# Residual and bias enter the accumulation bank through the identity; the norm's statistics are read from the bank

## The chip, the cores and the metric

One Trainium2 chip. The program runs on 8 cores, each on its own 4 of the 32 sequences (256 tokens), with no exchange between cores. The metric is the device time of the slowest core in microseconds (us). Engines: PE is TensorE (matmuls; PEld are its weight loads), DVE is VectorE, ACT is ScalarE, POOL is GpSimd, SP is SyncE, which issues the DMAs.

## The reference, cut to what matters

Two layers of cross-attention and feed-forward with residuals, on x of 32 x 64 tokens x 128 features, context of 32 x 64 x 96, 16 heads of 64. `_layernorm` has no gain and no shift: (x - m) / sqrt(v + eps) over the last axis.

```python
x = x + _L0_xattn_ref(_layernorm(x, axis=-1), ctx_768, L0_xattn_Wq, L0_xattn_Wk, L0_xattn_Wv, L0_xattn_Wo, L0_xattn_bo)
x = x + _L0_ffn_ref(_layernorm(x, axis=-1), L0_ffn_W1, L0_ffn_b1, L0_ffn_W2, L0_ffn_b2)
x = x + _L1_xattn_ref(_layernorm(x, axis=-1), ctx_768, L1_xattn_Wq, L1_xattn_Wk, L1_xattn_Wv, L1_xattn_Wo, L1_xattn_bo)
x = x + _L1_ffn_ref(_layernorm(x, axis=-1), L1_ffn_Wg, L1_ffn_bg, L1_ffn_We, L1_ffn_be)
```

Attention ends in `out @ Wo + bo`, with out of 1024 features. The first feed-forward ends in `gelu(...) @ W2.T + b2`, with 512 hidden features and weights made ternary. The second one mixes 8 experts by the two largest values of a softmax gate. Everything is fp32.

## The kernel before

**Tiles.** A core's 256 tokens are two tiles (t = 0 and 1) of 128 tokens on 128 partitions, two sequences each. The residual stream has four versions, x_res[0] (the input) to x_res[3]; x_res[1] is after the first attention, x_res[2] after the first feed-forward, x_res[3] after the second attention. The last feed-forward adds x_res[3] by itself.

**Where a residual version is made.** The attention's output projection is the job `mix(l, t)`: eight fp32 matmuls of 128 x 128 into one PSUM bank, in two halves of four (i = 0 and 1, L328). The first feed-forward's second product is `down(t)`: four such matmuls (L348). One fp32 matmul of the code is two MATMUL records in the trace, so mix is x16 and down x8. When the bank is filled, DVE runs `add_residual(n, t)`: it adds the bank and x_bias[n-1] (the residual before plus the bias, made long before by POOL in `add_bias`, L643) into x_res[n] (L746), which frees the bank. Then `moments(n, t)`: the statistics of the 128 features (L706), their aggregate (L708) and variance + eps (L710). POOL raises this to the power -1/2 (`inverse_root`, L635); then DVE subtracts the mean and scales (`normed`, L720). For n = 3, `centred` (L715) only subtracts the mean and doesn't wait for POOL; the scale is applied later, in the gate's logits and in the gates. PE turns the result (`turn_normed`, L264), and the next products follow.

**Order.** Each engine has one program, written out by hand in order. PE's is the list at the end of its block, and `JOBS` repeats it. A job takes bank number (its place in JOBS) modulo 8. `begin` waits until the job 8 places earlier is emptied; `filled` and `emptied` are the waits on a job's bank being written and moved out. `WAITING` names three jobs before which PE runs filler matmuls on constants (`keep_busy`, L228). PE's order around the change is heads_out(0,0), keys(1,0), mix(0,0), turn_probs(0,1), keys(1,1), heads_out(0,1), turn_normed(1,0), keys(1,2), up(0), mix(0,1), down(0), keys(1,3), values(1,0), turn_normed(1,1), values(1,1), up(1), turn_normed(2,0), values(1,2), queries(1,0,0), down(1), queries(1,0,1), scores(1,0,0), turn_normed(2,1), scores(1,0,1) and so on. DVE's is in the same spirit: add_residual(2,1) and normed(2,1) stand directly ahead of the second layer's softmax, `shift(1,0,0)` (row maxima L727, subtraction L730) and `sums` (L737, L740).

**The end.** After mix(1,1), DVE does add_residual(3,1) and centred(3,1), then the gates of tile 0 (L800 to L821). PE does the experts' products (L360), logits of tile 1 (L354), the turned gates (L366) and the final sums (L378, L380). POOL's `combine(0)` (L650, L656, L659, L661) weights and adds four experts of tile 0 meanwhile; ACT weights the other four (`gated`, L558). DVE's gates of tile 1 end in gate_rs (L817), for which ACT's gated(1, ·) and DVE's combine(1) wait.

**A product with the identity that is there already.** `start_sum(0)` (L370) puts x_res[3] of tile 0 into the bank of the final sum with the identity as one operand:

```python
pe.matmul(begin("sum", t)[:, 0:D], ident[:, :], x_res[3][:, t, :], start=True, stop=False)
```

Of the kernel before, what the change touches and what calls it, by code (L numbers as in the profile page):

```python
# [7 lines left out]
def xattn_ffn_two_layers(nc, x, ctxT, wq, wk, wv, wo, bo, w1, b1, w2, b2, wg, bg, we, be, out):  # L8
# [9 lines left out]
    ALU, ACT, AX = mybir.AluOpType, mybir.ActivationFunctionType, mybir.AxisListType  # L18

    T, P, D = x.shape  # L20
# [7 lines left out]
    HP = INNER // P  # L28
# [3 lines left out]
    FC = F // P  # L32
# [11 lines left out]
    with es:  # L44
# [10 lines left out]
        ident = sb("ident", [P, P])  # L55
# [28 lines left out]
        ln_st = sb("ln_st", [P, 4, T, 6])  # L84
# [84 lines left out]
        def filled(engine, *name):  # L169

            engine.wait_ge(bank_filled, NUMBER[name] + 1)
            return bank[bank_no(*name)]

        def emptied(engine, *name):

            if name[0] == "y" and name[2] == 1:
                engine.wait_ge(gated_ready[name[1]], EH)
            else:
                engine.wait_ge(bank_free[bank_no(*name)], NUMBER[name] // BANKS + 1)

        def free(*name):
            return bank_free[bank_no(*name)]
# [34 lines left out]
        def _(pe):  # L217
# [13 lines left out]
            def begin(*name):  # L231

                if NUMBER[name] >= BANKS:
                    emptied(pe, *JOBS[NUMBER[name] - BANKS])
                keep_busy(bank[bank_no(*name)], WAITING.get(name, 0))
                return bank[bank_no(*name)]
# [63 lines left out]
            def heads_out(l, t, turn):  # L300
# [9 lines left out]
                for n in range(HALF):  # L310
                    for b in range(PB):
                        for i in range(2):
# [5 lines left out]
                            if turn == 1 and n == HALF - 1 and b == PB - 1:  # L318
                                finish(last, "o", l, t, i)

            def mix(l, t, i):

                dst = begin("mix", l, t) if i == 0 else bank[bank_no("mix", l, t)]
                if i == 0:
                    pe.wait_ge(ld_o[l], 16)
                emptied(pe, "o", l, t, i)
                for j in range(i * HALF, (i + 1) * HALF):
                    last = pe.matmul(dst[:, 0:D], oT[t][:, j, :], wo_sb[l][:, j, :], start=(j == 0), stop=(j == HP - 1))  # L328
                if i == 1:
                    finish(last, "mix", l, t)  # L330

# [9 lines left out]

            def down(t):
                dst = begin("down", t)
                emptied(pe, "up", t)
                if t == 0:
                    pe.wait_ge(tern_ready[1], 4)
                for c in range(FC):
                    last = pe.matmul(dst[:, 0:D], hT[:, t, c, :], w2T[:, c, :], start=(c == 0), stop=(c == FC - 1))  # L348
                finish(last, "down", t)

            def logits(t):
# [349 lines left out]

        @block.vector
        def _(dve):
            def moments(n, t):
                step = 2 * n
                dve.bn_stats(ln_st[:, n, t, :], x_res[n][:, t, :]).then_inc(ln_step[t], 1)  # L706
                dve.wait_ge(ln_step[t], step + 1)
                dve.bn_aggr(ln_mv[:, n, t, :], ln_st[:, n, t, :]).then_inc(ln_step[t], 1)  # L708
                dve.wait_ge(ln_step[t], step + 2)
                dve.tensor_scalar(ln_ve[:, n, t:t + 1], ln_mv[:, n, t, 1:2], EPS, None, ALU.add).then_inc(ln_var[t], 1)  # L710
# [30 lines left out]

            def add_residual(n, t):
                name = SUMS[n] + (t,)
                dve.wait_ge(res_ready[t], n)
                src = filled(dve, *name)
                dve.tensor_tensor(x_res[n][:, t, :], src[:, 0:D], x_bias[n - 1][:, t, :], ALU.add).then_inc(free(*name), 1)  # L746
                emptied(dve, *name)
                moments(n, t)

            def thresholds():  # L750

# [95 lines left out]
            dve.memset(ones[:, :], 1.0).then_inc(ones_ready, 1)  # L847
            for t in range(T):
                dve.wait_ge(ld_x[t], 16)
                moments(0, t)  # L850
            normed(0, 0)
            normed(0, 1)
            for i, (w, ready) in enumerate(((w1_in[:, :], ld_w1), (w2_in[:, :, :].rearrange("p c d -> p (c d)"), ld_w2))):
# [116 lines left out]
```

## Time and profile before

| | us |
|---|---|
| device time, median of 3 runs (lowest, highest) | 83.15 (82.82, 83.7) |
| span of the profiled execution, slowest core (core 5) | 81.0 |
| device time of the profiled execution by itself | not listed apart from the three |
| spans of all 8 cores | 77.2 to 81.0 |
| PE busy, share of the span | 70.1 (87%) |
| DVE busy | 45.0 (56%) |
| ACT busy | 37.1 (46%) |
| POOL busy | 21.5 (27%) |
| HBM read / written by this core | 5.16 MB / 0.13 MB |

The span is from the first to the last instruction of one core; the median of the runs stands 2.15 us above it. The loads are over by about 27 us. In a chain or a timeline the first column is the start and the second the duration, both in us. In the chain of waits a matmul group's duration is the time it adds to the chain; in a timeline it is from the first start to the last end, which overlaps the next group by some 0.16 us.

### The profile page before, as it was taken

What the parts mean: (1) busy time and instruction counts of PE and PEld (TensorE: products, weight loads), DVE (VectorE), ACT (ScalarE), POOL (GpSimd) and SP (SyncE); (2) the same over time, 40 slices, a digit from 0 to 9 for tenths busy, and PEclk for the clock granted to TensorE, in tenths of its full rate; (3) what the DMA queues carried; (4) which work ended last, traced back from release to release, by engine and by line L of the source; (5) the groups of instructions that cost most, each with busy time, mean ns of one, the idle gap of its engine ahead of it and who ended that gap; (6) DMA issues with size and microseconds to landing.
All of it is one profiled execution on the core that took longest, in us unless ns stands there. A gap on an engine that the chain in (4) does not pass through costs nothing.

```text
span 81.0 us, 2062 instructions; the slowest of 8 cores (77.2 to 81.0 us)
## 1 busy us (share of the span) xinstructions
PE 70.1 (87%) x821; PEld 51.6 (64%) x821; DVE 45.0 (56%) x140; ACT 37.1 (46%) x79; POOL 21.5 (27%) x42
## 2 busy tenths in 40 slices
PE   5769899999873697999999999689689999999880
PEld 2157479959332384989995359577438897945460
DVE  0053007199999929042305630699999625287970
ACT  6002330352375379452752475578264803146530
POOL 5013000079992500731003410400410002026700
PEclk9999999999999999999999999999999999999998
DMA  0589975799983000000000000000000000000002
GB/s 20 178 73 209 311 193 99 210 270 249 275 310 142 18 8 0 0 0 8 0 0 4 0 0 0 8 0 4 0 8 0 0 8 0 0 0 0 0 0 65
DMA packets 3144, 5.41 MB, mean 67 GB/s; under 512 B 760, under 2 KB 1760, under 8 KB 3136
## 3 DMA queue, kind: packets, MB, share of 16 engines
q1 hardware_dynamic: 3136, 5.29, 24.8%
q8 instruction: 6, 0.10, 0.5%
q14 instruction: 2, 0.02, 0.1%
HBM read 5.16 MB, written 0.13 MB: 65 GB/s over the span
## 4 chain that ended last, share of the span: by engine, by line
PE 53%; DVE 20%; DMA 8%; issue 6%; ACT 4%; POOL 3%; SPq 2%; DVEq 0%; ACTq 0%
PE bank L328 9%; PE bank L246 8%; DMA wk_sb<-in_L_xattn_Wk 8%; PE bank L315 7%; PE bank L257 6%; PE bank L273 5%; PE bank L297 4%; DVE row_max L727 4%; DVE row_sum L737 3%; DVE probs L730 3%; DVE probs L525 3%; POOL probs L525 3%; PE bank L338 2%; PE bank L348 2%; PE bank L360 2%
## 5 line engine op out<-in xcount | busy, mean ns | idle before, releaser
L246 PE MATMUL bank<-cT,wk_sb 96*128 96x256 f32 x32 | 12.0, 519 | 1.4 <-DMA wk_sb<-in_L_xattn_Wk 1.4
L635 POOL TENSOR_TENSOR ln_rs<-ln_ve,neg_half 128x1 f32<-128x1 f32 x8 | 4.4, 551 | 31.6 <-DVE ln_ve L710 31.6
L246 PEld LDWEIGHTS bank<-cT,wk_sb 96*128 96x128 f32 x32 | 7.7, 262 | 4.2 <-issue 2.2
L273 PEld LDWEIGHTS bank<-xnT,wq_sb 128*128 128x128 f32 x64 | 9.1, 223 | 1.2 <-issue 0.8
L273 PE MATMUL bank<-xnT,wq_sb 128*128 128x128 f32 x64 | 9.6, 309 | 0.0
L479 ACT ACTIVATE kT<-bank 128x512 f32<-128x512 f32 x7 | 4.2, 597 | 10.2 <-PE bank L246 10.1
L328 PE MATMUL bank<-wo_sb,oT 128*128 128x128 f32 x64 | 8.2, 279 | 0.8 <-ACT oT L479 0.8
L315 PEld LDWEIGHTS bank<-pT,v 64*64 64x64 f32 x256 | 7.8, 135 | 1.5 <-issue 1.4
L257 PE MATMUL bank<-wv_sb,cT 96*64 96x512 f32 x32 | 8.6, 618 | 0.0
L328 PEld LDWEIGHTS bank<-wo_sb,oT 128*128 128x128 f32 x64 | 7.5, 192 | 1.5 <-issue 1.5
L315 PE MATMUL bank<-pT,v 64*64 64x64 f32 x256 | 8.3, 219 | 0.0
L479 ACT ACTIVATE qT<-bank 128x512 f32<-128x512 f32 x8 | 4.7, 593 | 7.1 <-PE bank L273 7.1
L746 DVE TENSOR_TENSOR x_res<-bank,x_bias 128x128 f32<-128x128 f32 x6 | 1.7, 290 | 10.7 <-PE bank L328 7.9
L297 PE MATMUL bank<-ident,probs 128*128 128x128 f32 x32 | 4.9, 279 | 3.1 <-POOL probs L525 2.4
L479 ACT ACTIVATE pT<-bank 128x512 f32<-128x512 f32 x8 | 4.7, 596 | 5.3 <-PE bank L297 5.2
L287 PEld LDWEIGHTS bank<-kT,qT 64*64 64x64 f32 x256 | 4.4, 134 | 3.3 <-issue 3.0
L297 PEld LDWEIGHTS bank<-ident,probs 128*128 128x128 f32 x32 | 3.4, 141 | 4.7 <-issue 4.6
L287 PE MATMUL bank<-kT,qT 64*64 64x64 f32 x256 | 5.3, 223 | 1.1 <-ACT qT L479 1.1
L525 POOL TENSOR_TENSOR probs<-probs,row_inv 128x512 f32<-128x512 f32 x3 | 3.1, 1042 | 11.8 <-DVE row_inv L740 11.8
L534 ACT ACTIVATE probs<-probs 128x512 f32<-128x512 f32 x8 | 4.9, 627 | 2.9 <-DVE probs L730 2.9
L737 DVE TENSOR_REDUCE row_sum<-probs 128x8 f32<-128x512 f32 x8 | 5.4, 675 | 1.5 <-ACT probs L534 1.5
L730 DVE TENSOR_TENSOR probs<-bank,row_max 128x256 f32<-128x256 f32 x16 | 5.9, 409 | 0.0
(92 smaller groups left out, 103.7 us busy)
## 6 DMA issues: line engine op xcount, KB each, us to landing
wq_sb<-in_L_xattn_Wq SPq DMA_DIRECT2D x2, 512.0 KB, 10.4
wo_sb<-in_L_xattn_Wo SPq DMA_DIRECT2D x2, 512.0 KB, 10.9
wv_sb<-in_L_xattn_Wv SPq DMA_DIRECT2D x2, 384.0 KB, 11.0
w_in<-in_L_ffn_W SPq DMA_DIRECT2D x2, 256.0 KB, 9.3
we_sb<-in_L_ffn_We SPq DMA_DIRECT2D x1, 512.0 KB, 12.3
wk_sb<-in_L_xattn_Wk SPq DMA_DIRECT2D x2, 192.0 KB, 4.9
wk_sb<-in_L_xattn_Wk SPq DMA_DIRECT2D x1, 384.0 KB, 11.1
x_res<-in_x SPq DMA_DIRECT2D x2, 64.0 KB, 3.2
```

The source lines that it names most:

```text
L246: last = pe.matmul(dst[:, n * TOKENS:(n + 1) * TOKENS], wk_sb[l][:, j * P:(j + 1) * P], cT[:, :], start=True, stop=True)
L257: last = pe.matmul(dst[p * NK:(p + 1) * NK, :].rearrange("k (j d) -> k j d", j=HP), cT[:, b * NK:(b + 1) * NK], w[:, p, :, :], start=True, ...
L273: last = pe.matmul(dst[:, n * P:(n + 1) * P], wq_sb[l][:, j * P:(j + 1) * P], xnT[2 * l][:, t, :], start=True, stop=True)
L287: last = pe.matmul(dst[p][b * NQ:(b + 1) * NQ, n * NK:(n + 1) * NK], qT[t][p * DH:(p + 1) * DH, j, b * NQ:(b + 1) * NQ], kT[l][p * DH:(p + ...
L297: last = pe.transpose(dst[:, n * P:(n + 1) * P], probs[t][:, i * HALF + n, :, :], ident[:, :])
L315: last = pe.matmul(dst[i][p * DH:(p + 1) * DH, n * P + q:n * P + q + NQ], v[l][p * NK:(p + 1) * NK, t * PB + b, j, :], pT[t][p * NK:(p + 1 ...
L328: last = pe.matmul(dst[:, 0:D], oT[t][:, j, :], wo_sb[l][:, j, :], start=(j == 0), stop=(j == HP - 1))
L479: engine.activation(dst, src, ACT.Copy).then_inc(free(*name), 1)
L525: engine.tensor_tensor(e, e, r.unsqueeze(2).to_broadcast([P, 2 * HALF, NK]), ALU.mult).then_inc(probs_ready[i][t], 1)
L534: act.activation(e, e, ACT.Exp, scale=SCALE).then_inc(exp_ready[t], 1)
L730: dve.tensor_tensor(probs[t][:, i * HALF:(i + 1) * HALF, p, :], src[p], row_max[:, l, t, i, p, :].unsqueeze(2).to_broadcast([P, HALF, NK]) ...
L737: dve.tensor_reduce(row_sum[:, l, t, heads, :].rearrange("p j a -> p (j a)"), half_probs(l, t, i), axis=AX.X, op=ALU.add).then_inc(sum_rea ...
```

## The change

Each of the six jobs mix(0,t), down(t) and mix(1,t) now begins with one more fp32 matmul, with the identity as one operand and x_bias as the other (`start_residual`), which opens the accumulation; the products that follow add to it. PE waits there for x_bias (`res_ready`). DVE no longer adds: it reads the statistics from the bank (`moments` with the bank as its input), does the aggregate and the variance, and then copies the bank to x_res, which frees the bank. x_res is still what `normed` and `centred` read.

```diff
+            def start_residual(n, t, dst):
+                pe.wait_ge(res_ready[t], n)
+                pe.matmul(dst[:, 0:D], ident[:, :], x_bias[n - 1][:, t, :], start=True, stop=False)
+
             def mix(l, t, i):
 
                 dst = begin("mix", l, t) if i == 0 else bank[bank_no("mix", l, t)]
                 if i == 0:
+                    start_residual(2 * l + 1, t, dst)
                     pe.wait_ge(ld_o[l], 16)
                 emptied(pe, "o", l, t, i)
                 for j in range(i * HALF, (i + 1) * HALF):
-                    last = pe.matmul(dst[:, 0:D], oT[t][:, j, :], wo_sb[l][:, j, :], start=(j == 0), stop=(j == HP - 1))
+                    last = pe.matmul(dst[:, 0:D], oT[t][:, j, :], wo_sb[l][:, j, :], start=False, stop=(j == HP - 1))
...
             def down(t):
                 dst = begin("down", t)
+                start_residual(2, t, dst)
                 emptied(pe, "up", t)
...
-            def moments(n, t):
+            def moments(n, t, rows):
                 step = 2 * n
-                dve.bn_stats(ln_st[:, n, t, :], x_res[n][:, t, :]).then_inc(ln_step[t], 1)
+                dve.bn_stats(ln_st[:, n, t, :], rows).then_inc(ln_step[t], 1)
...
             def add_residual(n, t):
                 name = SUMS[n] + (t,)
-                dve.wait_ge(res_ready[t], n)
-                src = filled(dve, *name)
-                dve.tensor_tensor(x_res[n][:, t, :], src[:, 0:D], x_bias[n - 1][:, t, :], ALU.add).then_inc(free(*name), 1)
+                src = filled(dve, *name)[:, 0:D]
+                moments(n, t, src)
+                dve.tensor_copy(x_res[n][:, t, :], src).then_inc(free(*name), 1)
                 emptied(dve, *name)
-                moments(n, t)
```

On PE, at down(1), between the two halves of queries(1,0) (with the waits; - is before, + is now):

```order
 L273 MATMUL bank<-xnT,wq_sb 128x128 [waits bank_free4,ld_q1,bank_free6]
 L273 MATMUL bank<-xnT,wq_sb 128x128 x3
-L348 MATMUL bank<-w2T,hT 128x128 [waits bank_free3,bank_free7]
-L348 MATMUL bank<-w2T,hT 128x128 x3
+L323 MATMUL bank<-x_bias,ident 128x128 [waits res_ready1,bank_free7]
+L354 MATMUL bank<-w2T,hT 128x128 [waits bank_free3]
+L354 MATMUL bank<-w2T,hT 128x128 x3
 L273 MATMUL bank<-xnT,wq_sb 128x128 [waits bank_free4,bank_free0]
 L273 MATMUL bank<-xnT,wq_sb 128x128 x3
```

One matmul (L323) stands ahead of the job's own four; it takes over the wait for the free bank, beside a wait for x_bias. It is the same at mix(0,0), mix(0,1), down(0), mix(1,0) and mix(1,1), there ahead of the wait for the heads' output.

On DVE, from the residual to the norm of tile 1 after down(1), before:

```order
L746 TENSOR_TENSOR x_res<-bank,x_bias 128x128 [waits bank_filled,res_ready1]
L706 BN_STATS ln_st<-x_res 128x6 [waits bank_free7]
L708 BN_AGGR ln_mv<-ln_st 128x2 [waits ln_step1]
L710 TENSOR_SCALAR ln_ve<-ln_mv 128x1 [waits ln_step1]
L720 TENSOR_SCALAR xn<-x_res,ln_mv,ln_rs 128x128 [waits ln_rstd1]
```

and now:

```order
L712 BN_STATS ln_st<-bank 128x6 [waits bank_filled]
L714 BN_AGGR ln_mv<-ln_st 128x2 [waits ln_step1]
L716 TENSOR_SCALAR ln_ve<-ln_mv 128x1 [waits ln_step1]
L752 COPY x_res<-bank 128x128
L726 TENSOR_SCALAR xn<-x_res,ln_mv,ln_rs 128x128 [waits ln_rstd1,bank_free7]
```

The add ahead of the statistics has become a copy behind the variance; the first instruction has one wait where it had two, and the last one has two where it had one. DVE's count of instructions is the same, and ACT's, POOL's and SP's programs are as before.

## Rows read from the trace of the kernel before

**Rows 1.** Cores: the slowest one's span, mean granted TensorE clock.

```profile
core 5: 81.0 us, clock 0.996
```

**Rows 2.** Core 5: stretch, us, busy PE PEld DVE ACT POOL, PEclk, DMA, GB/s.

```profile
40.00:50.00 10.00, 9.94 (x68) 6.79 (x67) 2.98 (x11) 5.31 (x15) 1.94 (x4) 1.00 0.00 1
50.00:59.00 9.00, 6.87 (x162) 5.88 (x160) 7.53 (x22) 5.31 (x10) 2.01 (x3) 1.00 0.01 3
59.00:70.00 11.00, 10.89 (x176) 8.79 (x176) 6.80 (x18) 4.81 (x9) 0.55 (x1) 1.00 0.01 3
```

**Rows 3.** The chain of waits: start, us, what, from mix(0,0) to the softmax.

```profile
32.55 2.02 PE bank L328 x16
...
42.17 0.89 PE bank L348 x8
...
44.93 0.06 issue
...
47.39 0.11 PE bank L264
...
49.60 0.91 PE bank L348 x8
...
52.68 0.74 DVE row_max L727 x2
```

**Rows 4.** The chain of waits: the product with the identity of before.

```profile
72.95 0.22 PE bank L370 x2
```

**Rows 5.** Timeline of PE: start, us, what, [idle before <-releaser].

```profile
32.55 2.02 PE L328 MATMUL bank<-wo_sb,oT 128*128 128x128 f32 x16 [0.75 <-ACT oT L479]
...
51.32 0.69 PE L287 MATMUL bank<-kT,qT 64*64 64x64 f32 x32
...
59.06 0.63 PE L297 MATMUL bank<-ident,probs 128*128 128x128 f32 x4 [1.02 <-POOL probs L525]
```

**Rows 6.** Timeline of DVE, after mix(0,1) and around down(1).

```profile
42.69 0.29 DVE L746 TENSOR_TENSOR x_res<-bank,x_bias 128x128 f32<-128x128 f32 x1 [3.55 <-PE bank L328]
...
47.54 0.29 DVE L481 COPY xnT<-bank 128x128 f32<-128x128 f32 x1 [0.62 <-PE bank L264]
...
50.60 0.29 DVE L746 TENSOR_TENSOR x_res<-bank,x_bias 128x128 f32<-128x128 f32 x1 [2.77 <-PE bank L348]
50.93 0.29 DVE L706 BATCH_NORM_STATS2 ln_st<-x_res 128x6 f32<-128x128 f32 x1
...
52.29 0.47 DVE L720 TENSOR_SCALAR xn<-x_res,ln_mv,ln_rs 128x128 f32<-128x128 f32 x1 [0.66 <-POOL ln_rs L635]
```

**Rows 7.** Timeline of POOL around down(1) and at the end.

```profile
51.70 0.55 POOL L635 TENSOR_TENSOR ln_rs<-ln_ve,neg_half 128x1 f32<-128x1 f32 x1 [4.87 <-DVE ln_ve L710]
52.22 0.45 POOL L643 TENSOR_TENSOR x_bias<-x_res,res_bias 128x128 f32<-128x128 f32 x1
...
75.72 0.72 POOL L659 TENSOR_TENSOR acc<-acc 128x256 f32<-128x256 f32 x1 [0.34 <-ACT acc L558]
```

**Rows 8.** Timeline of ACT, second layer.

```profile
53.44 0.26 ACT L479 ACTIVATE xnT<-bank 128x128 f32<-128x128 f32 x1
...
55.50 0.62 ACT L534 ACTIVATE probs<-probs 128x512 f32<-128x512 f32 x1
```

**Rows 9.** Timeline of DVE, the end.

```profile
71.23 0.29 DVE L746 TENSOR_TENSOR x_res<-bank,x_bias 128x128 f32<-128x128 f32 x1
...
73.17 0.29 DVE L817 TENSOR_SCALAR gate_rs<-g_soft,g_top_inv,ln_rs 128x8 f32<-128x8 f32 x1
...
75.72 0.74 DVE L817 TENSOR_SCALAR gate_rs<-g_soft,g_top_inv,ln_rs 128x8 f32<-128x8 f32 x1
...
77.75 0.27 DVE L839 TENSOR_TENSOR half_sum<-acc 128x128 f32<-128x128 f32 x1
```

**Rows 10.** Groups of DVE by line and shape: busy us, mean ns.

```profile
L481 DVE COPY oT<-bank 128x512 f32<-128x512 f32 x3 | 2.1, 689 | 2.3 <-PE bank L315 2.3
...
L763 DVE TENSOR_SCALAR tern_gt<-w_in,w_neg 128x512 f32<-128x512 f32 x1 | 0.5, 485 | 0.0
```

More of the change, by code:

```diff
@@ L347, in down @@
                 for c in range(FC):
-                    last = pe.matmul(dst[:, 0:D], hT[:, t, c, :], w2T[:, c, :], start=(c == 0), stop=(c == FC - 1))
+                    last = pe.matmul(dst[:, 0:D], hT[:, t, c, :], w2T[:, c, :], start=False, stop=(c == FC - 1))
                 finish(last, "down", t)
@@ L849, in _ @@
                 dve.wait_ge(ld_x[t], 16)
-                moments(0, t)
+                moments(0, t, x_res[0][:, t, :])
             normed(0, 0)
```

## The prediction

> **What bounds the kernel now.** I read first the spans of the cores: the slowest is core 5 with 81.0 us, at a granted clock of 0.996, and all that follows is for it [rows 1]. The median of the runs, 83.15 us, stands 2.15 us above that span. The change touches nothing ahead of mix(0,0), at 32.55 us; so the question is what ends last behind it. The busy times by stretches show that from 40 to 50 us PE is busy 9.94 of 10.00 us, from 59 to 70 us 10.89 of 11.00, but from 50 to 59 us only 6.87 of 9.00, while DVE has 7.53 there [rows 2]. The chain of waits says the same in order: PE alone from 32.55 to 50.51 us (the last is down(1), L348), with one gap of 0.06 us at 44.93; then DVE, from the add of down(1) through norm and softmax, to POOL's normalisation [rows 3]; then PE again from 59.06 us [rows 5] to the logits of tile 1, and at the end DVE with the gates, ACT and PE. So the path is PE, DVE, PE, DVE. A matmul added to the two PE stretches is paid in full; an operation taken from DVE's norms pays only at down(1).
>
> **What the change adds on PE.** Six matmuls with the identity. The kernel has this very product already: x_res with the identity at L370, fp32, 128 x 128, two records, 0.22 us of the chain [rows 4]. down(1) agrees: eight records in 0.91 us, 0.23 for a matmul [rows 3].
> - mix(0,0): PE idles 0.75 us before it, until ACT has moved out the heads [rows 5]. The new matmul stands ahead of that wait and needs only x_bias, which POOL made long before. Nothing; without that idle it would be 0.22.
> - mix(0,1), down(0), down(1): all in the full stretch. 3 x 0.22 = +0.66.
> - The 0.06 us at 44.93 is PE waiting for tile 1's norm after mix(0,1) [rows 3]. PE now comes 0.44 us later, that norm 0.22 later less what DVE saves, so the wait is gone: -0.06.
> - mix(1,0), mix(1,1): in the full stretch behind 59 us [rows 2]. 2 x 0.22 = +0.44. Before mix(1,1) stand fillers, but they run whether or not they are needed, so they hide nothing.
>
> Bounds of one matmul: nothing, if it fell into a wait as at mix(0,0), and 0.23.
>
> **What it takes from DVE.** At down(1), from the add to the statistics is 50.60 to 50.93 us [rows 6]: 0.33 saved, because the statistics now start when the add did. The copy that takes the add's place follows the variance, while DVE idles 0.66 us for POOL's power [rows 6, 7]. A copy of this shape from a bank takes 0.29 us (47.54 us) [rows 6], so the power hides it, with some 0.3 us to spare; without that cover, up to 0.29. The first instruction has one wait instead of two: the copy at 47.54 started 0.04 us behind the end of PE's transpose, the add at 50.60 0.09 behind that of down(1) [rows 3, 6], so -0.05. `normed` has two waits instead of one, but its end isn't set by its own start: L720 takes 0.47 us and ends 0.09 after POOL's x_bias add, which began just before it [rows 6, 7]; `centred`, with nothing beside it on POOL, has less work and is no measure. I cost the wait at nothing, at most 0.05.
>
> What no row shows is statistics read from a bank. An add with one input in a bank takes 0.29, one from SBUF alone 0.27 (L839) [rows 6, 9]: I take +0.02 for the bank. Bounds: 0 and 0.10, five times that difference. The Trainium skill, in "VectorE: DVE Perf Modes", section "The TRN2 errata", gives a VectorE instruction 62 cycles more from PSUM than from SBUF, which speaks against this change; by that the statistics would cost about 0.065 us more, an estimate from that page, and the sum would be 0.05 higher. The trace's pair of adds doesn't agree: they differ by 0.02.
>
> DVE at down(1): -0.33 - 0.05 + 0.02 = **-0.36**.
>
> At the other norms the saving buys nothing: xn(1,0), xn(2,0) and xn(3,0) are ready before PE comes to them, and for n = 3 nothing is hidden, as `centred` doesn't wait for POOL: a copy for an add. The banks are freed some 0.7 us later, since the copy is now behind statistics, aggregate and variance. The one asked for again soonest is mix(1,1)'s, by the final sum at 72.95 [rows 4]; the add there ended at 71.52 [rows 9], so 0.7 us of room stay.
>
> **Does DVE keep the path from 50 to 59 us?** PE arrives there 0.60 us late (0.66 - 0.06), DVE 0.60 - 0.36 = 0.24 late. The first softmax scores run at 51.32 for 0.69 us [rows 5], so would end at 52.61, and DVE comes for them at 52.68 + 0.24 = 52.92 [rows 3]: still DVE. ACT's table load and xnT at 53.44 move by 0.60, which pushes the second exponent from 55.50 to about 56.1 and its end to 56.7 [rows 8]; DVE sums it at about 57.1. The room there is 0.3 us. PE's next wait, 1.02 us for POOL's probabilities at 59.06 [rows 5], has more.
>
> **Sum:** +0.66 - 0.06 - 0.36 + 0.44 = +0.68 us. Span 81.0 + 0.68 = 81.7; time 83.15 + 0.68 = **83.8 us**, 0.8% up, which a measurement of this kernel can hardly tell from no change (the bound is 1%, 0.83 us). I call it no change with a leaning to slower.
>
> **Rival 1: the tail wins a race.** In the end gate_rs of tile 1 (L817) takes 0.74 us; the same instruction of tile 0 takes 0.29 [rows 9]. POOL's add L659 runs from 75.72 to 76.44, and L817, which starts at the same 75.72, ends 0.02 behind it [rows 7, 9]: whoever is first holds the other. POOL's start hangs on ACT, DVE's on the order of its own program, which begins at the add at 71.23 us; with one wait fewer there DVE would be some 0.05 us earlier, less 0.02 for the statistics, and first. Then up to 0.74 - 0.29 = 0.45 us go, time 83.15 + 0.68 - 0.45 = 83.4. Against it: POOL's add then stands waiting and can hold the next DVE instruction, L821, instead, which gives most of it back. The Trainium skill ("SBUF — State Buffer", "SBUF: two separate sides") has an exclusive lock on a port pair that the two share, held for a whole instruction by the first to come; the trace agrees, with 0.74 against 0.29. Chance 0.2 for the full gain; that DVE is first but gains little is in the forecast.
>
> **Rival 2, slower: DVE's gain is lost and PE's lateness counts in full.** The place is ACT and PE between 52 and 57 us. If what follows the table load comes over 0.3 us later than I have it (the room found above), DVE waits for the second exponent, and the 0.36 is given back: the sum becomes 0.60 + 0.44 = +1.04, time 84.2, 1.3% up. The same price comes from a copy that holds POOL's power, or is held by it, over its whole 0.29 us. For it: ACT is in order and PE now comes 0.60 us late. Against it: 0.3 us of room in each, and a copy from a bank goes at 1.0 ns a column (0.69 us for 512, 0.29 for 128), slower than the 0.49 us of an instruction on 512 columns that is all in SBUF [rows 6, 10]; it isn't of the kind that was seen to wait for POOL at L817. Chance 0.17.
>
> **Rival 3, faster: the matmuls are nearly free** and DVE's gain counts. PE would need slack that the trace hides. With the five at nothing it is -0.06 - 0.36 = -0.42 us, and with rival 1 -0.87, 82.3 us. Against it: PE is busy 9.94 of 10.00 us there [rows 2]. Chance 0.08, and half of it without rival 1, which is within 1%.
>
> **Rival 4: it does less than it says,** the order of DVE's instructions being moved but no start earlier, because an instruction arrives late: the add after mix(0,1) started at 42.69 us, 0.52 behind PE's end at 42.17, against 0.09 at down(1) [rows 3, 6]. If such a delay moved to down(1), +0.5 on the sum, 84.3. Chance 0.05.
>
> **The numbers.** The forecast has 0.50. Around its +0.68 I see the bounds of the parts (-0.1 to +0.15) and the scatter of a median among runs that lie 0.88 us apart, so three in ten of it lie above +0.83: 0.15. Slower by over 1%: 0.15 + 0.17 (rival 2) + 0.05 (rival 4), less a little for those that stay under the bound: 0.33. Faster by over 1%: 0.04 of rival 3 and 0.03 for what I don't see: 0.07. Within 1%: 0.60. The range must reach rival 1 (83.4) and rival 2 (84.2) with some scatter: 83.2 to 84.4.
>
> **What would show it.** Right: L323 takes 0.22 us on PE each time; PE's idle time before mix(0,0) shrinks by as much and mix's own products start as before; DVE's statistics start 0.04 us behind down(1)'s last product, the copy runs beside the power, and the softmax starts 0.24 us later than before against mix(0,0); PE's second stretch is 0.44 longer. L817 of tile 1 at 0.74 or 0.29 decides rival 1; idle time of DVE before the second sums decides rival 2. The prediction would be wrong if the statistics from a bank took much over 0.31 us, or if PE absorbed the matmuls.

## The result, and the profile after

The changed kernel takes 86.12 us (median of 6 runs, 84.97 to 91.71) where the kernel before, on the same chip, takes 82.98 (6 runs, 82.61 to 83.7): a ratio of 1.035, 95% interval 1.0238 to 1.0463. I had forecast 83.8 in a range of 83.2 to 84.4, and "no change" as the likeliest. It is slower, by over four times what I had summed up, and outside the range. Medians here are over all runs, in some of which the cores of one die ran at a lower clock; the ratios and their intervals leave those runs out, so a ratio can differ a little from that of the medians. The profiled run is the fastest of the six, 84.97 us, 2.07 above its span.

Spans of three of its cores, the slowest among them (the others lie between):

```profile
core 1: 82.9 us, clock 0.966
...
core 4: 80.2 us, clock 0.985
...
core 7: 82.7 us, clock 0.943
```

The lower clock belongs nearly all to the time before mix(0,0) (on core 1 the granted clock is 0.50 from 28 to 29 us, 1.00 from 30 to 60); behind it the eight cores agree within 0.1 us in each stretch but the last wait, so the two kernels can be compared there, stretch by stretch, whatever the start was. (The spans alone grow by 1.9 us only, 81.0 to 82.9, because the slowest core of this run starts mix(0,0) at 31.80 us and that of before at 32.55.) I read the stretches from each core's instructions, in us:

| from ... to the next | before | after | forecast |
|---|---|---|---|
| mix(0,0)'s first product of its own | 18.70 | 18.88 | +0.24 |
| BN_AGGR of tile 1 behind down(1) | 1.42 | 1.42 | (in the row above) |
| first row maxima of layer 2 | 6.39 | 6.38 | 0 |
| first turned probabilities of layer 2, pT(1,0,1) | 14.75 | 15.09 | +0.44 |
| g_logit of tile 1 | 4.89 | 5.43 | 0 |
| y_out of tile 1 | 0.32 | 0.32 | 0 |
| issue of the second output DMA | 1.56 to 1.60 | 2.80 to 3.26 | 0 |
| SP sees it landed, to the end | 0.37 | 0.37 | 0 |
| sum | 48.4 | 50.7 to 51.2 | +0.68 |

The first four rows are the change as I had costed it, +0.51 where I had +0.68. The rest, +0.54 and +1.2 to +1.7, I had at nothing. (The expectations below call the stretch of 4.89 us "the tail", and most of them misname its ends: it runs from g_logit(1) to y_out(1).)

**The part that was forecast.** The chain of waits of after, core 1, as in [rows 3]:

```profile
31.72 0.22 PE bank L323 x2
31.94 1.88 PE bank L333 x16
...
39.63 0.22 PE bank L323 x2
39.85 1.79 PE bank L333 x16
41.64 0.22 PE bank L323 x2
...
44.63 0.26 PE bank L264
...
49.19 0.22 PE bank L323 x2
49.42 0.91 PE bank L354 x8
50.32 0.02 issue
50.35 0.31 DVE ln_st L712
...
51.79 0.16 DVE xn L726
51.95 0.16 issue
52.10 0.74 DVE row_max L733 x2
...
63.72 0.22 PE bank L323 x2
...
68.65 0.22 PE bank L323 x2
68.87 0.89 PE bank L333 x8
```

L323 is 0.22 us each time, paid in full at mix(0,1), down(0) and down(1). From mix(0,0)'s own start (31.80 in the timeline) to down(1)'s end is 18.52 us, where it was 17.96 [rows 3]: +0.56. That is 3 x 0.22 less 0.10: at 44.63 L264 takes 0.26, where it was 0.06 of waiting and 0.30. DVE starts 0.03 behind PE's end (it was 0.09), and its first instruction to the row maxima is 50.35 to 52.10, 1.75 us, where it was 50.60 to 52.68, 2.08 [rows 3, 6]. So DVE gives back 0.39, and +0.17 is left. At mix(1,1) the chain of before has another length for the first half:

```profile
69.01 0.99 PE bank L328 x8
```

so its 0.22 is paid only to 0.12, and the second stretch is +0.34, not +0.44. DVE's timeline of after at down(1), as in [rows 6]:

```profile
50.35 0.30 DVE L712 BATCH_NORM_STATS2 ln_st<-bank 128x6 f32<-128x128 f32 x1 [2.92 <-PE bank L354]
...
50.97 0.28 DVE L752 COPY x_res<-bank 128x128 f32<-128x128 f32 x1
51.79 0.40 DVE L726 TENSOR_SCALAR xn<-x_res,ln_mv,ln_rs 128x128 f32<-128x128 f32 x1 [0.54 <-POOL ln_rs L641]
```

The statistics take as long from the bank (mean 296 ns of six) as from SBUF in the kernel before (mean 293 ns of eight); the copy lies under POOL's power.

**The output DMA.** SP's waits name the first surprise; before and after:

```profile
SPq L44 <- DMA out<-y_out: 1.2, 1, 1.2
```

```profile
SPq L44 <- DMA out<-y_out: 2.9, 1, 2.9
```

(columns: us in total, times, longest). The write is 64 KB in both. What differs stands in the third part of the pages, the instruction fetches of queue q8, before and after:

```profile
q8 instruction: 6, 0.10, 0.5%
```

```profile
q8 instruction: 7, 0.11, 0.6%
```

PE's program has 28 records more (1709, now 1737: twelve MATMUL, twelve LDWEIGHTS, four waits), and one more block of instructions, 16,384 bytes, is fetched. It starts 0.55 to 0.76 us behind the issue of the second output DMA, on all eight cores, when PE has one record left, and takes 1.05 to 1.43 us. The DMA view of after, core 1, from 79.6 to 80.6 us and from 80.6 to 82.0 (forty slices each; DMA is the busy share of the 16 engines in tenths):

```profile
DMA  4332210000000000900002267889887422210000
...
q1 hardware_dynamic: 169, 0.07, 25.7%
q8 instruction: 1, 0.02, 8.9%
```

```profile
DMA  0000000000000000000000011010101010100000
...
DMA packets 9, 0.00 MB, mean 3 GB/s; under 512 B 1, under 2 KB 9, under 8 KB 9
```

The second transfer starts at about 80.1 and all but nine of its packets are through by 80.54. Eight rows of 512 bytes, one sixteenth of its 128, and one packet of 4 bytes start between 81.42 and 81.87; the fetch ends at 81.43. On each of the eight cores it is nine packets that start within 0.02 us of the fetch's end or later, and SP sees the transfer 1.12 to 1.19 us behind that end, wherever it lies (1.64 to 2.13 us behind the issue). The trace doesn't name the DMA engine; but one sixteenth is the share of one of 16 engines, and it stands behind the fetch.

**The tail.** DVE's gates of tile 1 and POOL's adds, of before (core 5; [rows 7] and [rows 9] have L659 and L817) and of after (core 1):

```profile
71.07 0.17 DVE L793 TENSOR_TENSOR g_hot<-expert_no,g_idx 128x16 f32<-128x16 f32 x1
...
73.81 0.23 DVE L775 SCALAR_TENSOR_TENSOR g_logit<-bank,ln_rs,bg_all 128x8 f32<-128x8 f32 x1 [0.22 <-PE bank L354]
...
74.61 0.18 DVE L793 TENSOR_TENSOR g_hot<-expert_no,g_idx 128x16 f32<-128x16 f32 x1
```

```profile
73.54 1.04 POOL L650 TENSOR_TENSOR acc<-acc,gate_rs 128x512 f32<-128x512 f32 x1 [0.66 <-DVE gate_rs L817]
74.65 0.73 POOL L656 TENSOR_TENSOR acc<-acc 128x256 f32<-128x256 f32 x1
```

```profile
70.83 0.17 DVE L798 TENSOR_TENSOR g_hot<-expert_no,g_idx 128x16 f32<-128x16 f32 x1
70.93 0.29 DVE L712 BATCH_NORM_STATS2 ln_st<-bank 128x6 f32<-128x128 f32 x1
...
73.58 0.23 DVE L780 SCALAR_TENSOR_TENSOR g_logit<-bank,ln_rs,bg_all 128x8 f32<-128x8 f32 x1 [0.29 <-PE bank L360]
...
74.38 0.72 DVE L798 TENSOR_TENSOR g_hot<-expert_no,g_idx 128x16 f32<-128x16 f32 x1
...
75.64 0.59 DVE L817 TENSOR_TENSOR g_soft<-g_choice 128x8 f32<-128x8 f32 x1
76.26 0.50 DVE L822 TENSOR_SCALAR gate_rs<-g_soft,g_top_inv,ln_rs 128x8 f32<-128x8 f32 x1
```

```profile
73.23 1.04 POOL L656 TENSOR_TENSOR acc<-acc,gate_rs 128x512 f32<-128x512 f32 x1 [0.98 <-DVE gate_rs L822]
74.35 0.72 POOL L662 TENSOR_TENSOR acc<-acc 128x256 f32<-128x256 f32 x1
75.48 0.72 POOL L665 TENSOR_TENSOR acc<-acc 128x256 f32<-128x256 f32 x1 [0.41 <-ACT acc L564]
76.28 0.46 POOL L667 TENSOR_TENSOR half_sum<-acc 128x128 f32<-128x128 f32 x1
```

Before, g_hot of tile 1 (0.18 us) starts 0.04 ahead of POOL's add of two halves. After, it starts 0.03 behind it and ends 0.03 behind it, after 0.72 us; then g_soft, 0.15 us when alone, lasts until POOL's next add is over, and gate_rs until the one after that. (The first g_hot in each block is tile 0's; what follows it is the first instruction of the last norm, in before the add at 71.23 [rows 9].)

### The profile page after: what moved, and what is told of

Read it like the earlier page. It is cut to its first block, busy times and chain, and to the rows that moved or that the text cites. A ratio compares the mean times of both kernels' runs of the same rounds, so it can differ in the third digit from the quotient of the medians.

```text
span 82.9 us, 2090 instructions; the slowest of 8 cores (80.2 to 82.9 us)
## 1 busy us (share of the span) xinstructions
PE 71.4 (86%) x833; PEld 52.6 (63%) x833; DVE 44.9 (54%) x140; ACT 37.2 (45%) x79; POOL 21.5 (26%) x42
## 4 chain that ended last, share of the span: by engine, by line
PE 57%; DVE 21%; DMA 7%; issue 4%; POOL 3%; SPq 2%; DVEq 0%
PE bank L315 11%; PE bank L333 9%; PE bank L246 9%; DMA wk_sb<-in_L_xattn_Wk 7%; PE bank L257 7%; PE bank L297 4%; DVE row_max L733 3%; PE bank L273 3%; DVE row_sum L743 3%; DVE probs L736 3%; DVE probs L531 3%; POOL probs L531 3%; PE bank L343 2%; PE bank L354 2%; PE bank L366 2%
## 5 line engine op out<-in xcount | busy, mean ns | idle before, releaser
L315 PEld LDWEIGHTS bank<-pT,v 64*64 64x64 f32 x256 | 8.5, 144 | 2.3 <-issue 2.2
L257 PE MATMUL bank<-wv_sb,cT 96*64 96x512 f32 x32 | 9.5, 676 | 0.0
L315 PE MATMUL bank<-pT,v 64*64 64x64 f32 x256 | 9.0, 229 | 0.0
L273 PEld LDWEIGHTS bank<-xnT,wq_sb 128*128 128x128 f32 x64 | 7.8, 194 | 1.5 <-issue 1.3
L273 PE MATMUL bank<-xnT,wq_sb 128*128 128x128 f32 x64 | 8.2, 279 | 0.4 <-ACT xnT L485 0.4
L712 DVE BATCH_NORM_STATS2 ln_st<-bank 128x6 f32<-128x128 f32 x6 | 1.8, 296 | 10.6 <-PE bank L333 7.7
L485 ACT ACTIVATE v<-bank 128x512 f32<-128x512 f32 x8 | 4.7, 592 | 3.4 <-PE bank L257 3.4
```

Of the source, the lines that this page charges most:

```text
L257: last = pe.matmul(dst[p * NK:(p + 1) * NK, :].rearrange("k (j d) -> k j d", j=HP), cT[:, b * NK:(b + 1) * NK], w[:, p, :, :], start=True, ...
L273: last = pe.matmul(dst[:, n * P:(n + 1) * P], wq_sb[l][:, j * P:(j + 1) * P], xnT[2 * l][:, t, :], start=True, stop=True)
L315: last = pe.matmul(dst[i][p * DH:(p + 1) * DH, n * P + q:n * P + q + NQ], v[l][p * NK:(p + 1) * NK, t * PB + b, j, :], pT[t][p * NK:(p + 1 ...
L485: engine.activation(dst, src, ACT.Copy).then_inc(free(*name), 1)
```

## The experiments

Two theories on the output DMA, in the words of the expectations: **T1**, the length of PE's program brings a fetch that meets the transfer; **T2**, the products or the new order do it by themselves. On the tail: the two engines hold each other by order of arrival, against something in the change that makes the gates slow. Where PE's program is made longer, it is with products of 8 x 8 on constants, in time in which PE waits (two records each, and no part of the result):

```diff
+            def lengthen(dst, products):
+                for n in range(products):
+                    pe.matmul(dst[0:8, 0:8], one16[:, :].to_broadcast([P, 8]), one16[:, :].to_broadcast([P, 8]),
+                              start=True, stop=True)
...
             keep_busy(bank[BANKS - 1], WARM_UP)
+            lengthen(bank[BANKS - 1], 14)
```

**1. The kernel before, 28 records longer** (the diff above).

> The kernel before, with 14 products of 8 x 8 on constants added behind the warm-up, 28 PE instructions, in PE's wait for the first weights; PE's program is then as long as in the changed kernel (which has 28 records more than before), nothing else differs. Theory 1 (length): in the changed kernel PE's longer program causes one more fetch of 16 KB of instructions at the very end, on all cores, during the output DMA, which then takes 2.8 to 3.3 us to be seen by SP against 1.6. Then this kernel shows the same fetch behind 77 us, output DMAs of about 3 us, and is 1.3 to 1.6 us slower than before. Theory 2 (the DMA is late for another reason, tied to the moved DVE work or to the identity products): no late fetch, 1.6 us, time as before. In both, the stretches from mix(0,0) to y_out are as before to within 0.1 us.

Measured: 83.17 us against 82.82, ratio 1.0095 (1.0032 to 1.0158). The seventh fetch is there on six cores, but it starts 1.05 to 1.20 us ahead of the second output DMA's issue. Where it is over by then, the transfer is seen after 1.56 to 1.59 us; on the two cores where it reaches 0.05 and 0.12 past the issue, after 1.65 and 1.73. So length alone brings a fetch, and an overlap costs; the full price wasn't seen. The stretches behind mix(0,0) are as before, so the 0.3 to 1.6% of the ratio isn't in them.

**2. The changed kernel, 63 records longer** (64 instructions: 14 such products behind the warm-up, 18 ahead of the turned probabilities of (0,0,1)).

> The changed kernel with 32 products of 8 x 8 added in PE's idle time early on (14 behind the warm-up, 18 before the transposes of the first probabilities' second half), 64 PE instructions more. Theory 1 (length and its place): the last fetch of instructions comes 64 PE instructions earlier, some 4 to 6 us, and is over before the output DMA begins; the DMA is seen after 1.6 us again, and the kernel is 1.2 to 1.6 us faster than the changed kernel although it does more: about 84.1 where before is 83.0. Theory 2: output DMA still 3 us, time as the changed kernel or a little slower.

Measured: 84.05 us, ratio 1.0144 (1.0046 to 1.0241). It does more than the changed kernel and is some 1.7 us faster by the ratios (0.0206 x 82.8). The stretches are the changed kernel's, 18.88, 15.09 and 5.43, but no fetch starts behind the output's issue (one reaches 0.08 past it), and the transfer is seen after 1.56 to 1.68. That speaks against T2.

**3. The kernel before, 90 records longer** (46 products).

> The kernel before with 46 such products (92 PE instructions), as long a program as the changed kernel with 32. Theory 1: the late fetch is there but ahead of the output DMA; time as before within 0.5%. If added instructions cost time by themselves, it is slower by more than the kernel before with 14.

Measured: 83.77 us (4 runs), ratio 1.0172 (1.0054 to 1.029); I had expected nothing. Behind mix(0,0) all is as before, with the transfer at 1.56 to 1.66 and on one core 1.88 (fetch until 0.16 past the issue). That core doesn't end last. What makes the runs longer lies ahead of mix(0,0) or between the runs, and I didn't settle it; so every kernel with added products may carry some tenths of it.

**4. POOL's add made late, kernel before.**

```diff
                 pool.wait_ge(acc_step[t], 1)
+                pool.wait_ge(gate_ready[1], 1)
                 pool.tensor_tensor(pair_sum
```

> The kernel before; POOL's first addition of the weighted experts of tile 0 waits for the gates of tile 1 (one wait more, nothing else). Theory 3 (POOL's adds and DVE's two-input instructions hold each other at the end): from g_logit(1) to the second y_out is 4.89 us before and 5.43 in the changed kernel, because g_hot (0.18 alone) comes 0.03 us behind a POOL add instead of ahead of it. Without the meeting gate_rs takes 0.29 instead of 0.74 and g_choice 0.24 instead of 0.45, so the stretch falls by 0.4 to 0.65 us, to about 4.3, and the time to about 82.5. Rival: POOL's half_sum comes too late for DVE's last adds, and the stretch is as long or longer.

Measured: 82.91 us against 82.82 (4 runs). The stretch g_logit(1) to y_out(1) falls from 4.89 to 4.44, gate_rs from 0.75 to 0.29; the second output is issued 0.50 instead of 0.32 behind y_out, since y_out of tile 0 waits for POOL's half_sum and both DMAs are issued back to back, and it is seen after 1.65 to 1.68. Net 0.2 us in the trace, too little for four runs.

**5 and 6. The change at down(1) alone,** without and with POOL's wait; the identity product and the new DVE order are there for (n, t) = (2, 1) only, and the fillers ahead of o(1,0,0) and logit(1) are gone.

> The change at down(1) alone, all five other places as before, and two filler products on constants fewer (before o(1,0) and before the logits of tile 1), so that PE's program has no more instructions than before. Theory: this is the one place where the norm is on the path: from mix(0,0) to the aggregate after down(1) 18.70 - 0.33 - 0.05 + 0.22 = 18.54 us, every later stretch as before (14.75, 4.89), output DMA 1.6: 0.16 us faster than before, 0.2%, which the clock can't tell, but the trace can. Rival: a first instruction that reads its statistics from the bank loses more than 0.15 us there, and the stretch is 18.70 or longer.

> The same with POOL's addition after the gates of tile 1, as tried alone on the kernel before (there the tail from g_logit(1) fell from 4.89 to 4.44 and the second output DMA was issued 0.18 later). If the two add up: 0.16 + 0.20 = 0.36 us faster than before, 0.4%. If they don't, because the earlier DVE moves a meeting of DVE and POOL again, the tail differs from 4.44.

Measured: 83.69 us against 83.41, ratio 1.0063 (1.0021 to 1.0106), and with the wait 82.99 us (7 runs). The first stretch is 18.53, 0.17 less than before: 0.22 paid, 0.39 given back, as in the forecast's arithmetic. But the tail is 5.43 us, though nothing in the last norm is changed; with POOL's wait it is 4.44. From pT(1,0,1) to g_logit(1) it takes 14.82 instead of 14.75: with no filler ahead of the logits of tile 1, PE waits 0.23 us for ACT's move there.

**7. The kernel before, 10 records longer.**

> The kernel before with 5 products of 8 x 8 behind the warm-up, 10 PE instructions more (with 28 more, the additional fetch began 1.05 to 1.2 us ahead of the second output DMA's issue and mostly missed it; in the changed kernel it begins 0.55 to 0.76 us behind the issue). Theory 1 (a fetch that meets the output DMA delays it, whatever the rest of the kernel does): if the fetch now begins behind the issue, the wait for the DMA is 2.8 to 3.3 us instead of 1.6 and the time 1.3 to 1.7 us longer; if the program is still too short for it, there is no fetch and the time is that of before. Theory 2 (the delay needs the changed kernel's work): a wait of 1.6 us even if a fetch falls there.

Measured: 83.5 us against 83.41, ratio 1.0006 (0.9954 to 1.0058); no late fetch, all stretches as before. 1719 records are still short enough.

**8. The changed kernel (63 records longer, as in 2) with the copy first and the statistics from x_res.**

```diff
-                moments(n, t, src)
                 dve.tensor_copy(x_res[n][:, t, :], src).then_inc(free(*name), 1)
                 emptied(dve, *name)
+                moments(n, t, x_res[n][:, t, :])
```

> The changed kernel with its 32 small products (as in b), but DVE copies the bank to x_res first and takes the statistics from x_res: the identity products without the reading from the bank. From mix(0,0) to the aggregate after down(1), 18.88 there: if the gain of DVE is the 0.33 us of an operation taken from the path, it is about 19.21; if reading from the bank costs what it saves, it stays near 18.88. The stretch from the probabilities to the logits stays 15.09, which is PE's. The tail has the same number of DVE instructions in the same time; whether it is 5.43 or 4.89 tells if the 0.05 us of a wait saved at its start, which is saved here too, decides the meeting with POOL.

Measured: 85.06 us in one run. The first stretch is 19.13 to 19.20: the products are paid and nothing but the shorter wait is given back. So statistics ahead of the copy are worth 0.25 to 0.32 us, once. The tail is 5.43 here too. The expectation had asked what that would mean: it isn't the statistics that decide the meeting with POOL, but, by what is left, the one wait fewer at the norm's first instruction, which this kernel has as well.

**9. The kernel before, 18 records longer** (nine products).

> The kernel before with nine products of 8 x 8 behind the warm-up, 18 instructions more on PE (1727 records), all of them in the time in which PE waits for data. If the length of PE's program decides (T1), a seventh instruction fetch is there, as in the changed kernel with 28 more, but its place in time hangs on how PE's instructions stand against the fetch. With 28 more it began 1.05 to 1.20 us ahead of the second output transfer's issue, so with 18 it should begin later, behind that issue, and the transfer is then seen after 2.8 to 3.3 us instead of 1.56 to 1.60: 1.2 to 1.7 us slower than before, about 84.3. If the fetch isn't there, or lies ahead of the issue, within 0.5% of before. If the length plays no part and the change's own products delay the transfer (T2): within 0.5%, with the transfer at 1.6 us, whether or not there is a fetch behind the issue.

Measured: 84.49 us (4 runs) against 82.76, ratio 1.0215 (1.006 to 1.0371). All stretches are as before, but the seventh fetch now starts 0.53 to 0.95 us behind the issue on seven cores, and there the transfer is seen after 2.91 to 3.36 us; on the eighth core there is no fetch, and 1.59. Its pages and SP's wait on the slowest core:

```profile
q8 instruction: 7, 0.11, 0.6%
```

```profile
SPq L44 <- DMA out<-y_out: 2.9, 1, 2.9
```

Nine tiny products at the start, in a kernel without the change, make its full price: T1 as foretold, and by what the eighth core shows, T1 by the fetch itself. On the seven cores nine packets stand behind the fetch, and the transfer is seen 1.12 to 1.20 us behind its end, as in the changed kernel.

**10. The changed kernel, made shorter.** All six identity products stay.

```diff
-    WARM_UP = 6
+    WARM_UP = 2
...
-        WAITING = {("o", 1, 0, 0): 1, ("mix", 1, 1): 3, ("logit", 1): 1}
+        WAITING = {}
```

> The changed kernel with 18 instructions fewer on PE: the five fillers of WAITING and four of the six warm-up products are gone (1719 records); all six identity products stay. T1: no late instruction fetch, the second output transfer is seen after 1.6 us instead of 2.8 to 3.3, so 1.2 to 1.7 us less than the changed kernel: about 84.3, ratio to before 1.012 to 1.018. T2 (the products themselves delay the transfer): 86, ratio 1.035. Either way the tail from pT(1,0,1) to g_logit(1) takes 4.9 to 5.5 us, and PE's stretches may lose a tenth through a lower clock.

Measured: 83.83 us (4 runs) against 82.76, ratio 1.0179 (1.0039 to 1.032). 1722 records (15 fewer, not 18), six fetches, the transfer at 1.56 to 1.59 on all cores:

```profile
q8 instruction: 6, 0.10, 0.5%
```

```profile
SPq L44 <- DMA out<-y_out: 1.2, 1, 1.2
```

The six products without the fetch cost nothing at the output. The tail stays at 5.43.

**11 and 12. The change at down(1) alone, all fillers kept,** with POOL's wait and without.

> The change at down(1) alone, all fillers kept (1715 records), and POOL's first add of pair_sum waits for DVE's gates of tile 1. If the gain of the statistics from the bank at down(1) and that of the decided race add up: 18.53 to mix(0,0)'s end stretch (0.17 less than before), tail 4.44 instead of 4.89, the second output transfer issued 0.2 later: 0.3 to 0.4 us less than before, ratio 0.995 to 0.997. If a filler less was what helped in the kernel without fillers: 0.1 less or nothing. A late instruction fetch isn't expected.

> The same without POOL's wait: the change at down(1) alone, all fillers kept. Without the fillers the tail from pT(1,0,1) to g_logit(1) took 5.43 us, as in the changed kernel, though nothing of the last norm or of the gates was changed. If it was the missing filler ahead of logit(1) that turned the order of DVE and POOL there, the tail is back at 4.89 us; if the change at down(1) turned it, 5.43.

Measured with the wait: 82.49 us (12 runs, 81.25 to 83.38) against 82.76 (17 runs), ratio 0.9917 (0.9853 to 0.9981), a gain of 0.2 to 1.5%, and the only kernel of this study whose interval lies below 1. Its stretches are 18.53, 4.44, 0.50 and 1.64 to 1.70: 0.4 us less than before; the rest of its 0.7 is not in the stretches. Without the wait (one run, 83.0) the tail is back at 4.89. So it was the missing fillers that had turned the tail in 5: from g_logit of tile 0 to that of tile 1 it is 3.61 us there and 3.55 here, as before. PE comes to tile 1's logits later, while POOL's adds start from tile 0's gates.

**13. The shorter changed kernel with POOL's wait** (edits of 10 and 4).

> The changed kernel with 18 instructions fewer on PE, as in the run before, and POOL's first add of pair_sum waits for DVE's gates of tile 1. If the 0.54 us of the tail are the two engines holding each other (theory), the stretch from pT(1,0,1) to g_logit(1) falls from 5.43 to 4.44 us, the second output transfer is issued 0.50 instead of 0.32 behind y_out, and the sum is 0.8 less than without the wait: about 83.0, ratio to before near 1.00. If the last norm in its new form is late by itself (rival), 0.45 us come off as they do in the kernel before and the stretch keeps 4.9 to 5.0.

Measured: 83.52 us (4 runs, 83.01 to 88.94) against 82.55; the trace has the stretch at 4.44 on all cores, 0.50 and 1.65 to 1.70, a sum of 48.7 behind mix(0,0). Its gates of tile 1, DVE, core 3:

```profile
75.11 0.18 DVE L799 TENSOR_TENSOR g_hot<-expert_no,g_idx 128x16 f32<-128x16 f32 x1
...
76.00 0.29 DVE L823 TENSOR_SCALAR gate_rs<-g_soft,g_top_inv,ln_rs 128x8 f32<-128x8 f32 x1
```

With POOL's adds behind the gates, g_hot, g_soft and gate_rs have the times of tile 0's. All of the 0.54 us is the two engines holding each other, and 0.45 more that was there before. Against 82.55 it isn't faster: +0.52 of products, less what POOL's wait brings.

**14 and 15. The change without the last norm, and at the last norm alone.** A tuple says which norms take the new form: (1, 2), and (3,).

```diff
+                    if 2 * l + 1 in BY_PRODUCT:
+                        start_residual(2 * l + 1, t, dst)
...
+                if n in BY_PRODUCT:
+                    src = filled(dve, *name)[:, 0:D]
```

> The change at mix(0,0), mix(0,1) and both down-projections alone; the last norm (n = 3, mix(1,0) and mix(1,1)) as before. If the new form of the last norm turned the order of DVE and POOL at the end, the tail from pT(1,0,1) to g_logit(1) is 4.89 us as before; if something ahead of it did, 5.43. PE's stretch up to the second layer's softmax 18.88 us, the one behind it 14.75. PE's program is some 18 to 20 instructions longer, so a late instruction fetch behind the second output transfer's issue, with that seen after 2.8 to 3.3 us, is expected, as in the kernel before with 18 more.

> The change at the last norm alone (mix(1,0) and mix(1,1)); the others as before. If the new form of the last norm turned the order of DVE and POOL, the tail is 5.43 us; if not, 4.89. 18.70 us to mix(0,0)'s end stretch, 15.09 behind the second softmax (+0.34). No late instruction fetch, the transfer at 1.6 us.

Measured, one run each against 82.55: 85.0 and 83.4 us. Without the last norm: 18.88, 14.75, tail 4.89, and, at 1728 records, a fetch 0.54 to 1.07 us behind the issue with the transfer at 2.61 to 3.26. The last norm alone: 18.70, 15.09, tail 5.43, 1718 records, no late fetch, 1.56 to 1.59. The two costs I had at nothing come apart: the tail belongs to the last norm, the fetch to the number of instructions. At the last norm alone, DVE of core 7 has

```profile
73.66 0.23 DVE L790 SCALAR_TENSOR_TENSOR g_logit<-bank,ln_rs,bg_all 128x8 f32<-128x8 f32 x1 [0.29 <-PE bank L363]
...
74.46 0.72 DVE L808 TENSOR_TENSOR g_hot<-expert_no,g_idx 128x16 f32<-128x16 f32 x1
```

and its wait for PE's logits is 0.29 us, as after, against 0.22 before.

Nine kernels in one table, by how the last fetch stands against the output (us from the second output's issue, negative is ahead; records of PE on most cores; the number of the experiment in brackets):

| kernel | PE records | late fetch | starts | seen by SP after |
|---|---|---|---|---|
| before | 1709 | none | | 1.56 to 1.60 |
| last norm alone (15) | 1718 | none | | 1.56 to 1.59 |
| before + 10 (7) | 1719 | none | | as before |
| after, shorter (10) | 1722 | none | | 1.56 to 1.59 |
| before + 18 (9) | 1727 | 7 of 8 cores | 0.53 to 0.95 | 2.91 to 3.36 |
| without last norm (14) | 1728 | all | 0.54 to 1.07 | 2.61 to 3.26 |
| after | 1737 | all | 0.55 to 0.76 | 2.80 to 3.26 |
| before + 28 (1) | 1737 | 6 of 8 | -1.20 to -1.05 | 1.56 to 1.73 |
| after + 63 (2) | 1800 | 3 of 8 | -1.34 to -1.20 | 1.56 to 1.68 |

## Why the prediction was wrong

The terms of the sum came out nearly as forecast. What failed were two steps that the sum had at nothing: the last gates, and the output behind them.

**The products: right in kind.** 0.22 each, hidden at mix(0,0). PE's idle time before mix(0,0) shrinks from 0.75 to 0.53 on core 5, and mix starts when ACT's move allows. The 0.06 us at 44.93 became 0.10. At mix(1,1) 0.10 was hidden that I had paid. PE's terms: +0.90 measured (0.56 + 0.34), +1.04 forecast (0.60 + 0.44).

**DVE at down(1): right.** -0.39 against -0.36. My +0.02 for statistics from the bank was not there. Nor were the 0.065 us that I had worked out from "VectorE: DVE Perf Modes", section "The TRN2 errata", in the Trainium skill; here the trace doesn't agree: 0.29 to 0.30 us from either memory. The second wait of `normed` does show (L726 starts 0.66 behind the start of POOL's power, where L720 started 0.59 behind it [rows 6, 7]), and L726 takes 0.40 where L720 took 0.47, which pays for it.

**DVE keeps the path from 50 to 59 us: right**, 6.38 against 6.39; rival 2 didn't come. Nor did rival 3 or 4. DVE's wait of 0.52 at 42.69 is gone in after, where the statistics start at 41.67, 0.03 behind the products' end; it moved to nowhere on the path.

**"Tail 0" failed: +0.54.** Rival 1 was the right place and the wrong race. I had looked at L817, which starts with L659, and had DVE come earlier and win. The race that decides is an earlier one, g_hot against L656, and before the change DVE had won it by 0.04. And DVE doesn't come earlier relative to POOL but later. The gates of both tiles start from PE's logits, 3.55 us apart in both kernels. But POOL's adds start from the end of tile 0's gates, and the norm of tile 1 stands inside these on DVE. Its first instruction starts 0.16 us behind the start of g_hot of tile 0 where it has two waits, 0.09 where it has one (71.07 to 71.23 before, 70.83 to 70.93 after, rounded). That is the whole gain, and as much as the second wait of `normed` costs. The norm itself has as many instructions as before, and from its first one to the next of tile 0's gates, g_inv, it is 1.13 us in both. From g_logit to gate_rs of tile 0 it is then 2.84 us on all cores, where it was 2.90; POOL's start, tied to gate_rs, moves 0.07 ahead against the gates of tile 1, and a lead of 0.04 becomes a lag of 0.03. So rival 1 had the right gain, 0.05, and the wrong winner: it went to POOL. I had written that at n = 3 the saving buys nothing; it bought POOL an earlier start, and that cost 0.54 us. (In experiment 5, without the fillers, it is g_logit of tile 1 that comes 0.06 us later, with the same end.) The Trainium skill ("SBUF — State Buffer", "Who interferes with whom") has a VectorE instruction with two SBUF inputs contend with GpSimd's reads, with the issue order to decide who waits; the trace agrees: g_hot has two SBUF inputs and takes 0.18 or 0.72 us by 0.07 us of order.

**The output DMA, never in the sum: +1.2 to +1.7.** I had counted each product by its time and not as instructions to be fetched. The page of before shows six fetches for q8, and experiments 7, 9 and 10 put the edge between 1722 and 1727 records: 13 to 18 more than before has. The change adds 28. Length isn't all of it: one core of experiment 9, with 1727 records, and two of experiment 1, with 1737, had no late fetch. The Trainium skill, in "Runtime: NRT & Kernel Launch", section "Instruction fetch mechanics", has instructions streamed in blocks of 16 KiB, with the crossing mostly hidden. The trace agrees on the size, 16,384 bytes, and on the hiding in the middle: in before, fetches start at 37.5, 59.9 and 65.9 us, in stretches in which PE hardly waits [rows 2, 3]. The one that meets the last write is not hidden, and costs what stands above.

The sum again: 0.18 + 0.34 + 0.54 + 1.2 to 1.7 = +2.3 to +2.8 us. Between the medians it is 3.14; the ratio, 1.035, makes it 2.9, with an interval from 2.0 to 3.8 that holds the sum. So most of the 3.1 us is found, and what may be left over, 0.1 to 0.8, isn't in the stretches. The slowest of eight cores counts, and the last wait now differs among cores by 0.46 us where it differed by 0.04; that goes the right way but wasn't measured by itself, and it stays open. So does what sets the moment of the fetch: with 1737 records it comes 0.6 us behind the issue in one kernel and 1.1 ahead of it in another.

## What to carry to other kernels

Count an added instruction twice: by its time, and against the end of the instruction stream. Where the page shows the fetches of an engine, a change of a few dozen instructions may add one, and near the last output it can cost more than the work itself; filler products are then the first to go (though here, in experiment 5, their going made the logits 0.06 us late and turned the race at the end). Where two engines contend by order of arrival, look for the closest pair, and ask for both sides where their start comes from: a saving on one side shifts the other. A wait that puts one of them firmly behind (here 0.45 to 0.99 us off the stretch, of which some 0.27 comes back at the output: 0.18 in the issue, 0.09 in the transfer) is safer than a lead of 0.04 us.

## What the runs showed of the hardware that I had not expected

- An instruction fetch of 16,384 bytes that meets a 64 KB write delays one sixteenth of it: the write was seen after 2.6 to 3.4 us instead of 1.6, 1.11 to 1.20 us behind the end of the fetch on each of 23 cores (after, experiments 9 and 14). A fetch that was over before the issue cost nothing, and one that reached 0.05 to 0.16 past it cost 0.1 to 0.3.
- BN statistics of 128 x 128 fp32 take 0.29 to 0.30 us from PSUM as from SBUF.
- A DVE instruction on 128 x 16 with two SBUF inputs took 0.18 us ahead of POOL's add and 0.72 behind it; in between lay 0.07 us of start time.
- One wait fewer moved DVE's next instruction 0.06 to 0.07 us ahead: the norm's first instruction started 0.15 to 0.16 us behind the start of g_hot with two waits (an add) and 0.09 with one (statistics, or in experiment 8 a copy), on all cores of all kernels.
